# Token normalisation, shared layers and slot rows moved between engines in a two-layer Flamingo kernel

**Trace summary.** How to read it: one execution, slowest core, us unless ns; L and a number is a source line. 1 busy time by engine, 2 the same in 40 slices (tenths; PEclk the granted TensorE clock), 3 DMA queues, 4 the chain that set the end, 5 groups by cost and what they waited for, 6 DMA issues and landing times.

```text
span 578.8 us, 8548 instructions
## 1 busy us (share of the span) xinstructions
PE 446.0 (77%) x1921; PEld 299.3 (52%) x1926; DVE 363.0 (63%) x885; ACT 207.4 (36%) x477; POOL 275.0 (48%) x278
## 2 busy tenths in 40 slices
PE   4982666766799889999999999958477766999800
PEld 3420222231436457888988888943244334777600
DVE  3857999999998872334333333464877567455632
ACT  2284555543563201333333333414322130444300
POOL 4116777666471014445444444327777043655073
PEclk9966799999799965999999999998655576999955
DMA  7978200000003902444444456623687501455533
GB/s 202 217 159 168 71 0 0 1 0 19 19 0 117 318 4 61 120 142 131 128 135 134 129 131 130 133 70 109 170 260 225 163 9 27 138 147 127 126 118 99
DMA packets 59632, 64.52 MB, mean 111 GB/s; under 512 B 8542, under 2 KB 53912, under 8 KB 59480
## 3 DMA queue, kind: packets, MB, share of 16 engines
q1 hardware_dynamic: 51256, 41.42, 24.4%
q0 software_dynamic: 8352, 22.82, 16.7%
HBM read 46.65 MB, written 17.56 MB: 111 GB/s over the span
## 4 chain that ended last, share of the span: by engine, by line
PE 47%; DVE 9%; POOL 9%; DMA 5%; issue 4%; ACT 0%; POOLq 0%; DVEq 0%
PE bank L1351 9%; POOL got L778 8%; PE bank L1333 6%; PE bank L1334 6%; PE bank L1355 5%; PE bank L1320 4%; DMA got<-y_rows,row_i 4%; PE bank L1375 3%; PE bank L1062 3%; PE bank L1201 3%; PE bank L1337 2%; DVE slot_hot L1779 2%; DVE xs L1664 1%; PE bank L1187 1%; PE bank L1378 1%
## 5 line engine op out<-in xcount | busy, mean ns | idle before, releaser
L767 POOL DMA_INDIRECT xg<-xn_rows,tok_of x110 | 104.2, 948 | 142.3 <-PE bank L1320 100.8
L716 POOL TENSOR_TENSOR inflow<-du,b_sb 128x512 f32<-128x512 f32 x64 | 79.8, 1273 | 39.5 <-ACT b_sb L850 39.4
L778 POOL DMA_INDIRECT got<-y_rows,row_i x64 | 62.6, 978 | 46.9 <-DMA y_rows<-yt 28.0
L1803 DVE COPY yt<-bank 128x256 f32<-128x256 f32 x110 | 46.5, 423 | 58.5 <-PE bank L1334 56.0
L974 ACT COPY xgT<-bank 128x256 f32<-128x256 f32 x110 | 40.9, 373 | 103.7 <-PE bank L1320 81.8
L1509 DVE TENSOR_TENSOR_SCAN state<-bank,inflow 128x512 f32<-128x512 f32 x64 | 74.7, 1204 | 2.6 <-POOL inflow L716 2.6
L1062 PE MATMUL bank<-prod,ident 128*128 128x512 f32 x128 | 64.7, 631 | 0.7 <-DVE prod L1517 0.7
L1351 PE MATMUL bank<-w,xgT 128*128 x316 | 62.1, 320 | 0.5 <-ACT xgT L974 0.5
L854 ACT ACTIVATE bank<-delta,a_neg 128x510 f32<-128x510 f32 x64 | 44.0, 691 | 45.5 <-DVE state L1509 45.5
L1812 DVE TENSOR_TENSOR hid<-bank,b_bc 128x176 f32<-128x176 f32 x79 | 27.0, 341 | 42.2 <-PE bank L1351 42.2
L1351 PEld LDWEIGHTS bank<-w,xgT 128*128 128x128 f32 x316 | 48.9, 195 | 0.9 <-issue 0.8
(11 more groups left out here) (230 smaller groups left out, 704.9 us busy)
## 6 DMA issues: line engine op xcount, KB each, us to landing
y_rows<-yt SPq DMA_DIRECT2D x110, 128.0 KB
w<-in_L_ffn_rw SPq DMA_DIRECT2D x8, 1408.0 KB, 12.4
b_bc<-in_L_ffn_rb SPq DMA_DIRECT2D x1, 2816.0 KB, 10.3
wgu<-in_L_ffn_Wg SPq DMA_DIRECT2D x4, 512.0 KB, 4.0
wgu<-in_L_ffn_Wu SPq DMA_DIRECT2D x4, 512.0 KB, 4.5
wd<-in_L_ffn_Wd SPq DMA_DIRECT2D x2, 1024.0 KB, 6.8
xg<-xn_rows,tok_of POOLq DMA_INDIRECT x110, 3.2
xn_rows<-xn SPq DMA_DIRECT2D x12, 128.0 KB, 6.5
```

Source lines behind the costliest of these rows:

```text
L716: pool.tensor_tensor(inflow[:, slot, h], du[:, h, cols(p)], b_sb[:, slot], ALU.mult).then_inc(s.inflow_made, 1)
L767: pool.indirect_dma_start(xg[:, t % R, :], None, ly.rows, bass.IndirectOffsetOnAxis(ap=tok_of[:, t:t + 1], axis=0)).then_inc(lp.gathered[t ...
L778: pool.indirect_dma_start(got[:, b, k, :], None, ly.y_rows, bass.IndirectOffsetOnAxis(ap=ly.row_i[:, j, k:k + 1], axis=0)).then_inc(ls.las ...
L1803: dve.tensor_copy(yt[:, u % R, :], bank[:, 6 + u % 2, 0:DM]).then_inc(lp.y_made, 1)
```

**Old kernel.**

| what | value |
|---|---|
| median of 3 runs | 580.52 us (578.37 to 581.11) |
| the profiled execution's own time | 580.66 us |
| its span | 578.8 us |
| PE busy | 446.0 us (77%) |
| DVE busy | 363.0 us (63%) |
| ACT busy | 207.4 us (36%) |
| POOL busy | 275.0 us (48%) |

**Task.**

```python
x = x + tanh(g_xattn[0]) * mamba(ctx_1024, layernorm(x))          # 16-state scan over (2 x 256 channels, 4 x 256)
x = x + tanh(g_ffn[0])   * moe0(layernorm(x))                     # 1024 tokens, 32 experts, top 6, 2 shared experts
x = x + tanh(g_xattn[1]) * attention(layernorm(x), ctx_1024)
x = x + tanh(g_ffn[1])   * moe1(layernorm(x))                     # 16 experts, top 2, 1 shared expert

def moe0(t):                                                      # t: 1024 x 256
    shared = sum(relu(t @ sw1[i] + sb1[i]) @ sw2[i] + sb2[i] for i in range(2)) / 2
    topk_p, topk_i = top_k(softmax(t @ router_w + router_b), 6)
    g = topk_p / sum(topk_p)
    return shared + sum over the 6 chosen e of g_e * (relu(t @ rw1[e] + rb1[e]) @ rw2[e] + rb2[e])
```

**Change tried.** ACT writes the four early normalised blocks, from a shift that DVE computes once. `slot_hot` has 24 rows instead of 8, `tile_hot` 8 blocks instead of 2, and in layer 0 ACT makes 12 of the 48 slot rows. On PE the last four turns stand ahead of the logits, one shared output stands ahead of the rank matmuls and one behind them, and the four remaining hidden layers all stand ahead of the map. One more rank matmul adds a constant to chosen entries; the tile counts come from a rounding by two small operations, and the multiplication by `chosen` is gone. The first gate operation waits for one sum less.

```diff
     U = 8
-    ACT_CHOICES = ((), ())
-    DVE_SLOTS, ACT_SLOTS = 6, 2
+    DVE_SLOTS, ACT_SLOTS = 16, 8
     R = 4
...
+        drop = sb("drop", [P, P], BF16)
+        shift0 = sb("shift0", [P, NT // 2])
...
-        tile_hot = sb("tile_hot", [P, 2, K0, TILES0], F16, on=r3e)
+        tile_hot = sb("tile_hot", [P, NT, K0, TILES0], F16, on=r3e)
...
-        def own_choices(ly):
-
-            return [k for k in range(ly.K) if k not in ACT_CHOICES[ly.i]]
+        by_act = ([(j, k) for j in range(NT) for k in range(K0) if k == K0 - 1 or (k == K0 - 2 and j % 2 == 0)], [])
+        by_dve = [[(j, k) for j in range(NT) for k in range(ly.K) if (j, k) not in by_act[ly.i]] for ly in layers]
 
...
 
-            if k in ACT_CHOICES[ly.i]:
-                return DVE_SLOTS + (j * len(ACT_CHOICES[ly.i]) + ACT_CHOICES[ly.i].index(k)) % ACT_SLOTS
-            return (j * len(own_choices(ly)) + own_choices(ly).index(k)) % DVE_SLOTS
+            if (j, k) in by_act[ly.i]:
+                return DVE_SLOTS + by_act[ly.i].index((j, k)) % ACT_SLOTS
+            return by_dve[ly.i].index((j, k)) % DVE_SLOTS
 
...
 
-        def hot_number(ly, j, q):
-
-            return j * (1 + len(own_choices(ly))) + q + 2
+        def hot_number(ly, j, k):
+
+            return (j + 1) + by_dve[ly.i].index((j, k)) + 1
 
...
         BASE_BANK = ((5, 6, 3, 2), (3, 4, 5, 6))
+        LATE_TURN_BANK = {5: 2, 6: 1, 7: 4, 8: 0}
         HIDDEN_BANK = (6, 6, 6, 6, 4, 2, 4, 2)
...
         ROW_TOP = 1 << 14
+        WHOLE = float(1 << 23)
         assert TILES0 * P < ROW_TOP
 
...
             const(pool.tensor_copy(iota_h[:], iota_i[:]))
+            const(pool.tensor_scalar(drop[:], ident[:], float(-ROW_TOP), None, ALU.mult))
             const(pool.iota(count_i[:], pattern=[[P, NT]], base=0, channel_multiplier=1))
...
                     for i in range(DS):
-                        if i == 7:
+                        if i == 6:
                             pool.wait_ge(norm.early_var, 1)
...
                 step(1, DS + i, i // 2, i % 2)
+                if i in (7, 8):
+                    act.wait_ge(norm.early_var, 2)
+                    for j in (2 * (i - 7), 2 * (i - 7) + 1):
+                        act.activation(xnA[:, j, :], xs[:, j, :], ACT.Identity, bias=shift0[:, j:j + 1],
+                                       scale=rstd[:, j:j + 1]).then_inc(norm.normed, 1)
                 if i == 9:
...
                 act.copy(xnT[:, :, j * P:(j + 1) * P],
-                         bank[:, 1 + n % 2, 0:DM].rearrange("p (k t) -> p k t", k=2)).then_inc(norm.turned, 1)
+                         bank[:, LATE_TURN_BANK.get(n, 1 + n % 2), 0:DM].rearrange("p (k t) -> p k t", k=2)
+                         ).then_inc(norm.turned, 1)
 
...
-            def act_choice(ly, j, k):
-
-                ls, slot, n = ly.s, map_slot(ly, j, k), 2 * (j * len(ACT_CHOICES[0]) + ACT_CHOICES[0].index(k))
-                if j >= 2:
-                    act.wait_ge(ls.map_used, map_number(ly, j - 2, k))
+            def act_choice(ly, n):
+
+                ls, (j, k) = ly.s, by_act[ly.i][n]
+                slot = map_slot(ly, j, k)
+                if n >= ACT_SLOTS:
+                    act.wait_ge(ls.map_used, map_number(ly, *by_act[ly.i][n - ACT_SLOTS]))
                 act.activation(slot_hot[:, slot, :], iota_f[:], ACT.Abs, bias=ly.slot_f[:, j, k:k + 1],
                                scale=-1.0).then_inc(a.act_hot_made, 1)
-                act.wait_ge(a.act_hot_made, n + 1)
+                act.wait_ge(a.act_hot_made, 2 * n + 1)
                 act.activation(slot_hot[:, slot, :], slot_hot[:, slot, :], ACT.Relu, bias=tokid[:, j:j + 1],
...
                 if ly.i == 0:
-                    for n in range(NSH * 2, NSH * 2 + 2):
+                    for n in range(NSH * 2, 2 * NSH * 2):
                         shared_hidden(n)
-                    act.wait_ge(ls.hot_made, 1)
-                    for j in range(NT):
-                        for k in ACT_CHOICES[0]:
-                            act_choice(ly, j, k)
-                        if j < 2:
-                            shared_hidden(NSH * 2 + 2 + j)
+                        if n == NSH * 2:
+                            act.wait_ge(ls.hot_made, 1)
+                        if n < 2 * NSH * 2 - 1:
+                            act_choice(ly, n - NSH * 2)
+                    for n in range(NSH * 2 - 1, len(by_act[0])):
+                        act_choice(ly, n)
 
...
                 pe.wait_ge(norm.normed, n)
-                if n > 2:
+                if n not in LATE_TURN_BANK:
                     pe.wait_ge(norm.turned, n - 2)
+                turn_bank = LATE_TURN_BANK.get(n, 1 + n % 2)
                 for k in range(2):
-                    mm = pe.transpose(bank[:, 1 + n % 2, k * P:(k + 1) * P], xn[:, j, k * P:(k + 1) * P], ident[:])
+                    mm = pe.transpose(bank[:, turn_bank, k * P:(k + 1) * P], xn[:, j, k * P:(k + 1) * P], ident[:])
                 mm.then_inc(norm.turned_psum, 1)
...
                         shared_out(ly, j)
-                    turn(5)
-                    turn(6)
+                    for n in range(5, NT + 1):
+                        turn(n)
                     for j in range(4, NT):
                         router_logits(ly, j)
-                        if j < 6:
-                            turn(j + 3)
-                    for j in range(2, 4):
-                        shared_out(ly, j)
+                    shared_out(ly, 2)
                 else:
...
                 pe.matmul(bank[:, rank_bank, rank_at:rank_at + W], before[:], ly.chosen, start=True, stop=False)
+                pe.matmul(bank[:, rank_bank, rank_at:rank_at + W], drop[:], ly.chosen, start=False, stop=False)
                 for d in range(1, NT):
...
                 if ly.i == 0:
-                    for n in range(NSH * 2, NSH * 2 + 2):
+                    shared_out(ly, 3)
+                    for n in range(NSH * 2, 2 * NSH * 2):
                         for k in range(2):
...
                 for j in range(NT):
-                    if ly.i == 0 and 1 <= j <= 2:
-                        for k in range(2):
-                            hidden_half(NSH * 2 + 1 + j, k)
-                    elif ly.i == 0 and j == 5:
+                    if ly.i == 0 and j == 5:
                         shared_out(ly, 4)
...
                         n = map_number(ly, j, k)
-                        if k in ACT_CHOICES[ly.i]:
-                            acts = ACT_CHOICES[ly.i]
-                            pe.wait_ge(a.act_hot_made, 2 * (j * len(acts) + acts.index(k) + 1))
+                        if (j, k) in by_act[ly.i]:
+                            pe.wait_ge(ls.hot_made, hot_number(ly, j, 0))
+                            pe.wait_ge(a.act_hot_made, 2 * by_act[ly.i].index((j, k)) + 2)
                         else:
-                            pe.wait_ge(ls.hot_made, hot_number(ly, j, own_choices(ly).index(k)))
+                            pe.wait_ge(ls.hot_made, hot_number(ly, j, k))
                         pe.matmul(bank[:, 0, 0:ly.tiles], slot_hot[:, map_slot(ly, j, k), :],
-                                  tile_hot[:, j % 2, k, 0:ly.tiles],
+                                  tile_hot[:, j, k, 0:ly.tiles],
                                   start=n == 1, stop=n == NT * ly.K).then_inc(ls.map_used, 1)
...
 
-            def early_norm_out(j):
+            def early_shift():
+
                 dve.wait_ge(norm.std_found, NT // 2)
-                dve.tensor_scalar(xnA[:, j, :], xs[:, j, :], meanvar[:, j, 0:1], rstd[:, j:j + 1],
-                                  ALU.subtract, ALU.mult).then_inc(norm.normed, 1)
+                dve.scalar_tensor_tensor(shift0[:], meanvar[:, 0:NT // 2, 0], -1.0, rstd[:, 0:NT // 2],
+                                         ALU.mult, ALU.mult).then_inc(norm.early_var, 1)
 
             def gate(p):
-                dve.wait_ge(s.y_summed, 2 * (p + 1) * DS)
                 dve.wait_ge(s.z_made, 4)
                 for h in range(2):
+                    dve.wait_ge(s.y_summed, 2 * (p + 1) * DS - 1 + h)
                     z = sz[:, 4 * p + h:4 * p + 4:2, :]
...
                                       ALU.add).then_inc(norm.early_var, 1)
-                if i == 6:
-                    for j in early:
-                        early_norm_out(j)
+                if i == 5:
+                    early_shift()
 
...
                 dve.wait_ge(ls.rank_psum, 2)
-                link(dve.tensor_tensor(ly.full, count.unsqueeze(2).to_broadcast([P, E, NT]),
-                                       fill_f[:].unsqueeze(1).to_broadcast([P, E, NT]), ALU.is_gt))
-                link(dve.tensor_reduce(ntiles[:, 0:E], ly.full, AX.X, ALU.add))
-                dve.tensor_scalar(row0[:, 0:E], ntiles[:, 0:E], float(P), float(ROW_TOP), ALU.mult, ALU.add)
+                link(dve.tensor_scalar(ntiles[:, 0:E], count, 1.0 / P, (P - 1) / (2 * P), ALU.mult, ALU.add))
```

(38 more changed lines are left out.)

**Outcome.** Faster: a run takes 2.4% less time than it did.

The changed kernel takes 566.17 us (median of 4 runs, 565.59 to 568.63) against 580.82 us before; the ratio is 0.976, 95% interval 0.972 to 0.980. The execution that was profiled took 568.63 us, the slowest of its four; its span is 566.9 us, 11.9 us less than the span before.

What follows compares the result with a forecast made beforehand. One chain through DVE and PE sets the time from scan to tile loop, with a PE-bound loop behind. Terms 3.4 + 1.9 + 0.8 + 2.6 + 5.0 + 0.5 + 0.5 = 14.7 us, less 0.7, give 566.5 us; range 562.5 to 572.0.

Steps and rivals of the forecast that it cites:

- The scan: Four normalisations, 3.27 us on DVE, go to ACT and a small shift stays: about 3.0 us, 3.4 with the last gate.
- The 0.4 us forecast at the last gate: At the last gate, behind the scan: some 0.4 us more gain, on top of about 3.0 us from the normalisations.
- The head of the row chain: Ahead of the rank matmuls: one shared output goes behind them and the turns stand in a row, estimated 1.9 us.
- The shorter row chain: Row chain: `full`, the reduction behind it and the product with `chosen` give way to two small operations and one matmul, 0.8 us.
- The slot rows: Map: DVE makes 12 rows fewer and a wait goes; the map ends with DVE or just behind it, 2.6 us in all.
- 0.7 us off for waits on ACT: Scan and map: 0.7 us taken off the 14.7 us sum for waits on ACT.
- The hidden layers in one go: Ahead of the map: the hidden layers fill PE until about 13 rows are there; no gain of their own given.
- The outputs behind the map: Three shared outputs behind the map: PE without gaps keeps 2.4 GHz, about 5.4 us instead of 10.45, 5.0 us less.
- about 571 us for a clock that falls ahead of the outputs: Outputs behind the map: if the clock still falls before them, the kernel takes about 571 us.
- The tiles of the loop: First tiles of the loop behind the map: gain about 0.5 us if PE keeps 2.4 GHz.
- Layer 1: Layer 1 saves the same small operations as the row chain, 0.5 us.

**Why the prediction was right in time, and which of its steps were not.**

The forecast was 566.5 us and the time 566.17 us. The way the gain comes about is the one forecast: one chain from the scan to the tile loop lost work, and the outputs behind the map ran mostly at 2.4 GHz. In the profiled pair the first tile starts 14.8 us earlier. Of that about 4.9 us are in the scan and gate, 3.7 us between the third shared output and the end of the map, 4.3 us behind the map, and 1.7 us come before the scan, where nothing was changed. (The map is the 48 small matmuls from slot to token; an output is eight matmuls of the shared experts, and the one that lies between blocks of the map, `shared_out(ly, 4)`, is called the fourth.)

That forecast and time lie within 0.4 us is in part luck. The scan gave 1.5 us more than its term, the slot rows 1.0 us less and the outputs 0.7 us less. The 1.7 us before the scan were in no term, and they vary with the kernel: six variants of the changed kernel start the scan at 55.3 to 57.4 us, the kernel before at 57.2. The profiled execution gave 3.9 us back behind the loop, and it was 2.5 us slower than the median.

**Main cause.** Two things carry it: PE's clock behind the map (4.3 us, and 1.0 us more in the tiles) and what DVE lost in the scan (4.9 us). PE's spell at 1.2 GHz around the end of the map shrank from 23.9 us to 6.8 us, with a second one of 3.4 us, and the three shared outputs behind the map took 6.17 us instead of 10.45. Two runs bring the long spell back. With all slot rows on DVE the map ended 0.8 us later, the spell lasted 20.5 us, the outputs took 10.45 us, and the kernel was 1.4% slower (ratio to the kernel before 0.990 against 0.976). With one 2 us output of PE moved from between blocks 4 and 5 of the map to between 1 and 2, the same work, the map ended 1.5 us earlier, yet the spell lasted 17.1 us, the outputs took 10.44 us and the kernel was 0.9% slower (0.985; the two intervals just touch). In the scan, which DVE bounds, its four normalisations are gone: with them back on DVE alone the scan and gate took 2.0 us more, and the kernel was 0.7% slower (0.983; the intervals just touch here too).

**The scan, 3.4 us forecast, 4.9 us in the traces.** The step was that the 3.27 us of writes go to ACT and a small shift of 0.27 us stays. Right in kind, since ACT's writes (two in 1.08 us behind the decays of a step) delayed no decay that DVE waited for. But the 3.27 us were too long for their shape: single writes took 0.40 to 1.36 us in that profile, and 0.41 us each, 1.38 us for the four, when they were put back on DVE. The rest of the 4.9 us was in no term. The operation `vareps`, which the change leaves as it was, took 1.10 us before and 0.17 us after, 0.93 us less. And in the kernel before, PE got no product while DVE wrote, idled 4.29 us, and the clock fell to 1.2 GHz at about 146.4 us; the sums of the next step took 3.62 us instead of 1.88, and DVE had gaps of 0.38 and 0.85 us soon after, against one of 0.20 us in the changed kernel. With the writes back at 1.38 us there was only one such gap, of 0.21 us. So the writes as such are worth 1.1 us of the 2.0 us that this run lost in the scan, and more where they stretch; the other 0.9 us are `vareps`.

The 0.4 us forecast at the last gate did not come. DVE's gate operation starts 0.89 us behind the end of the last product instead of 1.53 us, but on PE a hidden layer of 1.88 us stands ahead of the gate's matmuls, and these start 3.0 us behind that product in both kernels.

**The head of the row chain, 1.9 us forecast, 1.5 us in the traces, and little of it in the end.** The step was that one of the two shared outputs goes behind the rank matmuls. These do start sooner. But with that output put back ahead of them, the rank matmuls started 1.25 us later and the first tile only 0.2 us later, counted from the third output; the ratio was 0.981, not to be told from 0.976. The map behind it absorbs a head start, because PE and ACT are what ends it.

**The shorter row chain, 0.8 us forecast, 0.81 us measured.** Three operations of 0.42 to 0.43 us gave way to two of 0.19 and 0.18 us and one matmul.

**The slot rows, 2.6 us forecast, 1.6 us measured.** The step that failed is that the map ends with DVE or just behind it. DVE had its last row at 201.07 us, the map's last matmul ended at about 203.3 us. ACT needs two operations for a row, 0.82 us from one row to the next against 0.22 us on DVE. PE's waits in the map end at 195.03, 195.85, 196.66, 197.48 and 198.30 us, so about 0.82 us apart, in the rhythm of ACT's rows; they add up to 3.2 us, and the clock fell near the end of them, at about 198.1 us. PE then did the fourth output in 3.75 us instead of 1.98 us. The last 18 matmuls of the map followed without a wait, and ACT's twelfth row, there at 201.43 us, was in time for them: so ACT held up the map as far as its fourth output, and PE at the low clock ended it. The forecast took 0.7 us off for waits on ACT in the scan and the map together, which was too little. The Trainium skill's page "VectorE: DVE Perf Modes", section "The TRN2 errata — SBUF-src ops pay a fixed extra latency per instruction", states a fixed cost for each instruction that reads SBUF, by its table 224 cycles at 1.2 GHz beside one cycle per element for ScalarE, an estimate of 0.29 us for 128 elements. By this the trace agrees in kind, since a write of ACT of 256 elements took 0.58 us and one of 128 elements 0.39 us, which is well over half, and differs in size: ACT's two operations of 128 elements took 0.39 and 0.49 us.

**The hidden layers in one go.** The forecast took them as filler until the rows are there. They do more: with two of them back between the map's blocks the kernel was 1.1% slower (0.987) and the map ended 3.85 us later, for ACT's rows queued behind activations whose matmuls PE had not done yet. In that profile it was not the clock: the outputs took 5.9 us. It was the fastest of its four executions, and its first tile came 3.6 us later, so the rest of the 1.1% (6 us) is not explained.

**The outputs behind the map, 5.0 us forecast, 4.3 us measured, for a reason that is half wrong.** The step was that PE works without gaps through most of the map and so keeps 2.4 GHz. It did not: PE was busy 0.78 us of the 2 us from 196 to 198 us, and the clock fell at about 198.1 us. It was back early enough for the larger part of the outputs. The forecast treated the clock as lost or kept, and gave about 571 us for a clock that falls ahead of the outputs; it did fall there, and the question was how long it stays low. At 2.4 GHz throughout the three outputs take 5.36 us, as they did with the writes back on DVE, so that size was right. The tiles of the loop gained 0.97 us, where 0.5 us were forecast.

**What stays open is what ends the low spell.** It lasted 6.8 us where 18 finished matmuls of the map stood right behind the fourth output (the changed kernel, and with the writes on DVE, the hidden layers spread, or both outputs ahead), and 17.1 to 23.9 us in the four others (the kernel before, all rows on DVE, that with the fourth output late, and the fourth output early). Waits within the spell do not explain it: with all rows on DVE and the fourth output late, PE was without a wait from 204.7 us to 219 us, and the clock rose only at about 225.9 us; with the writes back on DVE, PE waited 0.33 and 0.59 us after the fall, and it still rose 6.8 us after it. Each is one profiled execution, and the runs of one kernel spread by 1.3 to 7 us, so the spell may differ from run to run. PE's mean granted clock over the whole of each run speaks for a difference between the kernels all the same: 0.873 to 0.884 in the five runs of the changed kernel, 0.860 to 0.866 in the four with all rows on DVE; with the fourth output early it was 0.855 to 0.879, which overlaps.

The Trainium skill's page "TensorE: Matmul & The Clock Gate", section "What's actually happening", says that a monitor sets the clock by how busy the array has recently been, and that the moment varies between runs of one kernel. The first part the traces bear out only in part: in the changed kernel the clock fell where PE had been busy 0.78 of 2 us, but with the fourth output early it stayed at 0.50 over 10 us in which PE was busy all the time. The second part no run here shows, since each kernel has one profile; between kernels the moment varied where nothing was changed: the 32 convolution matmuls at the start took 15.78 us before and 14.25 us in the changed kernel, and 14.17 to 15.46 us in six variants of it.

**Layer 1, 0.5 us forecast, 0.1 us saved in the profiled pair, from its rank matmuls to the end of its map.** In both kernels some of its small operations are stretched by about 1 us each, at different places. Most of the 3.9 us given back behind the loop is PE's clock in the first tiles of layer 1 (1.6 us) and one slow write (1.5 us), neither of them tied to the change by any run.

**What to carry to other kernels.**

When work is moved off the bounding engine, look at what the next engine's queue holds in front of it: twelve small rows on ScalarE, 0.82 us each, set the pace of the map, and they in turn stood behind activations whose matmuls TensorE had to have done first. And what the moved rows gave was mostly not the 0.8 us at the end of the map but the shorter spell at 1.2 GHz behind it: without them the three outputs took 10.45 us instead of 6.17. Where TensorE's clock is low behind a stage with many waits, read where it falls and where it rises; moving one 2 us block of matmuls cost about 5 us here (0.9%) although the stage itself ended 1.5 us sooner. And a single row that looks too long for its shape (four writes in 3.27 us) should be checked against like operations before it enters a sum.

**What the runs showed of the hardware.**

- Short DVE operations are sometimes stretched by about 1 us, at places that change with the program: the same `vareps` operation took 1.10 us in the kernel before and with the writes back on DVE, and 0.17 us in the changed kernel and five variants; in layer 1's row chain the scan of tile ends took 1.18 us before, and after the change the operation ahead of it took 1.17 us.
- TensorE's low spell at 1.2 GHz can outlast 10 us of busy time: in the stretch from 204 to 214 us of the run with the early fourth output, PE was busy 10.00 of 10.00 us at a granted clock of 0.50.
- In the kernel before, the clock fell 2.6 us into a wait of PE of 4.29 us in the scan, at about 146.4 us; the next four sums then took 3.62 us instead of 1.88.
